# The front half of a two-layer block in an explicit per-operation order on each engine, and the expert stage with transposes and logits ahead of the choice

### What does this kernel compute?

```python
# A: masked attention of x over ctx, one head          (gate g_xattn[0])
x = x + tanh(g_xattn[0]) * softmax(mask(ln(x) @ ctx.T / 4)) @ ctx
# B: low-rank feed-forward, 128 -> 32 -> 512 -> 32 -> 128 (gate g_ffn[0])
x = x + tanh(g_ffn[0]) * (gelu(ln(x) @ U1 @ V1 + b1) @ U2 @ V2 + b2)
# C: 16-head attention over strided keys of ctx        (gate g_xattn[1])
x = x + tanh(g_xattn[1]) * (attend(ln(x) @ Wq.T, ctx @ Wk.T, ctx @ Wv.T) @ Wo.T + bo)
# D: 4-head self attention across the 32 batches, then 8 experts, top 1, with a capacity
n = ln(x);  y1 = ln1(n + mha(n))
y2 = ln2(y1 + gate * ((y1 @ w1[e] + b1[e]) @ w2[e] + b2[e]) if kept else y1)
x = x + tanh(g_ffn[1]) * y2
```

### Which lines change?

The step loop is gone from every engine. Each engine's front is written out, one operation after another, in an order that was computed from durations; the feed-forward stays in its low-rank form on both sides (`low_in`, `low_out`). Waits that came from the loop's bank rule (`job_before`) are written at the places where they apply, the score and probability semaphores are split by stage, `wcT` and `mbias` get buffers of their own, and residual and statistics are separate calls. The fourth `wc_job` and both `back_job`s move into the front, ahead of self attention, which waits for them. In the expert stage the four `hat_transposes` and the logits come with one expert before and one between them and the choice, instead of four.

```diff
-JOB banks by rule (job_bank, job_before)
+JOB_BANK = (4, 5, 7, 5, 4, 5, 7, 5, 4, 5, 4, 5, 4, 4)
...
-        wcT = vmT[:, 0:E * (P + 1)].rearrange("p (e n) -> p e n", e=E)
+        wcT = sb("wcT", [P, E, P + 1])
...
 TensorE, front (the whole loop over s replaced):
+            kt_job(0)
+            x_transposes(A, 0)
+            vt_job(0)
+            scores_a(0)
+            x_transposes(A, 1)
+            kt_job(1)
+            scores_a(1)
...
+            prob_transposes(0, 2)
+            x_transposes(B, 0)
+            prob_values(0, 2)
+            low_in_proj(0)
+            values_out(0)
+            prob_transposes(0, 3)
+            hidden(0, 0)
+            x_transposes(B, 1)
+            hidden(0, 1)
+            prob_values(0, 3)
...
+            hidden(2, 1)
+            ffn_out(0)
+            low_in_proj(3)
+            hidden(2, 2)
+            low_out_sums(1)
...
+            hidden(3, 3)
+            ffn_out(2)
+            low_out_sums(3)
+            query_c(0)
+            ffn_out(3)
+            scores_c(0)
+            x_transposes(C, 1)
+            vt_job(3)
...
+            prob_values(1, 3)
+            wc_half(2, 1)
+            keys_d(1)
+            wc_half(3, 0)
+            x_transposes(SA, 2)
+            query_d(1)
+            x_transposes(SA, 3)
+            keys_d(2)
+            query_d(2)
+            keys_d(3)
+            query_d(3)
+            wc_half(3, 1)
+            back_job(0)
+            back_job(1)
             pe.wait_ge(x3_ready, G)
-            pe.wait_ge(prep_taken, J_WC + 3)
+            pe.wait_ge(prep_taken, J_BACK + 2)
...
 TensorE, expert stage:
-            wc_job(3)
-            back_job(0)
             hat_transposes(0)
-            back_job(1)
             nc.tensor.transpose(ps[0:E, 5, 0:P], wcT[:, :, P], ident[:, :]).then_inc(c8_filled, 1)
+            expert(0)
             hat_transposes(1)
             logits(0)
+            hat_transposes(2)
+            logits(1)
+            hat_transposes(3)
+            logits(2)
+            logits(3).then_inc(lg_filled, 1)
             mm(ps[:, 5, P:2 * P], rep8[:, :, :].rearrange("e t f -> e (t f)"), c8[:, :]).then_inc(rep_filled, 1)
-            hat_transposes(2)
-            logits(1)
-            expert(0)
-            hat_transposes(3)
-            logits(2)
-            logits(3).then_inc(lg_filled, 1)
-            for i in range(1, 4):
-                expert(i)
+            expert(1)
             pe.wait_ge(chosen_ready, 1)
...
-            for i in range(4, G * E):
+            for i in range(2, G * E):
...
 VectorE, front (the loop replaced), around the feed-forward:
+            normalise(B, 2, x1, xn)
+            residual_a(3)
+            statistics(B, 3, x1)
+            normalise(B, 3, x1, xn)
+            residual_b(0)
+            statistics(C, 0, x2)
+            normalise(C, 0, x2, xn)
+            residual_b(1)
...
 GpSimd, end of the front:
+            rsqrt(C, 1)
+            pool.wait_ge(low_out_filled, G)
+            zero_keys(0)
+            rsqrt(C, 2)
+            mask_heads(kmT, J_KT, 2)
+            rsqrt(C, 3)
+            mask_heads(vmT, J_VT, 3)
+            zero_keys(1)
+            zero_keys(2)
+            zero_keys(3)
+            mask_heads(kmT, J_KT, 3)
+            rsqrt(SA, 0)
```

More of the change, by code:

```diff
@@ L157, in program @@
         mrow = hT[0:1, 0, :].bitcast(I32)
-        mbias = hT[0:1, 1, 0:NB * KEYS // 2].bitcast(BF16)
+        mbias = sb("mbias", [1, NB * KEYS], BF16)
         qcT = ctxT
@@ L218, in program @@
         vo_filled = sem("vo_filled")
[L219 to L222, removed]
+        negmax_ready, prob_a, prob_c, shifted, exped, x1_ready, x3_ready = (
+            sem(n) for n in ("negmax_ready", "prob_a", "prob_c", "shifted", "exped", "x1_ready", "x3_ready"))
+        score_filled, probT_filled, probT_ready, pv_filled = (
+            [sem(f"{n}{k}") for k in "ac"] for n in ("score_filled", "probT_filled", "probT_ready", "pv_filled"))
         low_in_filled, low_in_ready, low_out_filled, low_out_ready = (
@@ L318, in _ @@
             sp.wait_ge(stored, 16 * G)
[L322 to L327, removed]
         @block.gpsimd
@@ L381, in self_base @@
                                         ALU.add).then_inc(xr_ready, 1)
-            for g in range(G):
-                rsqrt(A, g)
             after(nc.gpsimd.memset(head_mask[:, :], 1.0))
@@ L390, in _ @@
                                           base=HD0 - 1, pattern=[[HD0, H0]], channel_multiplier=-1))
+            rsqrt(A, 0)
+            rsqrt(A, 1)
+            rsqrt(A, 2)
+            rsqrt(A, 3)
+            mask_heads(kmT, J_KT, 0)
+            mask_heads(kmT, J_KT, 1)
+            mask_heads(vmT, J_VT, 0)
+            pool.wait_ge(gates_ready, 1)
+            pool.wait_ge(ld_b2, 16)
+            after(nc.gpsimd.tensor_scalar(b2g[:, :], b2g[:, :], gates[:, 2:3], None, ALU.mult))
+            add_b2(0)
@@ L391, in _ @@
+            rsqrt(B, 0)
+            add_b2(1)
             pool.wait_ge(ld_bo, 16)
             nc.gpsimd.tensor_scalar(bo16[:, :], bo16[:, :], 1.0 / H0, None, ALU.mult).then_inc(bo_ready, 1)
[L393 to L421, removed]
@@ new lines, in _ @@
+            rsqrt(B, 1)
+            add_b2(2)
+            mask_heads(vmT, J_VT, 1)
+            rsqrt(B, 2)
+            rsqrt(B, 3)
+            add_b2(3)
+            rsqrt(C, 0)
+            mask_heads(vmT, J_VT, 2)
+            rsqrt(C, 1)
[8 more added lines that the diff above has]
+            zero_keys(3)
@@ L422, in _ @@
+            mask_heads(kmT, J_KT, 3)
+            rsqrt(SA, 0)
+            rsqrt(SA, 1)
+            rsqrt(SA, 2)
+            pool.wait_ge(ld_bc, 16 * 5)
+            nc.gpsimd.tensor_scalar(l2gb[:, :], l2gb[:, :], gates[:, 3:4], None, ALU.mult).then_inc(moe_const, 1)
+            after(nc.gpsimd.tensor_scalar(l2bb[:, :], l2bb[:, :], gates[:, 3:4], None, ALU.mult))
+            rsqrt(SA, 3)
             nc.gpsimd.tensor_copy(identb[:, :], ident[:, :]).then_inc(moe_const, 1)
@@ L461, in job @@
             def job(j):
-                return ps[:, job_bank(j), :]
+                return ps[:, JOB_BANK[j], :]
             def take_wc(i):
@@ L495, in take_probT @@
             def take_probT(k, g):
-                act.wait_ge(probT_filled, k * G + g + 1)
+                act.wait_ge(probT_filled[k], g + 1)
                 nc.scalar.activation(probT[:, g, :, :], ps[:, g, 0:2 * P].rearrange("p (i q) -> p i q", i=2),
-                                     ACT.Copy).then_inc(probT_ready, 1)
+                                     ACT.Copy).then_inc(probT_ready[k], 1)
             def take_low_in(g):
                 act.wait_ge(low_in_filled, g + 1)
+                if g >= 2:
+                    act.wait_ge(h_filled, (g - 1) * FC)
                 nc.scalar.activation(low_in[g % 2][:, :], ps[:, g, :], ACT.Copy).then_inc(low_in_ready, 1)
@@ L526, in exp_c, with take_qc, take_queries @@
                 nc.scalar.activation(v, v, ACT.Exp, scale=SCALE_C).then_inc(exped, 1)
[L528 to L532, removed]
+            def take_qc(g):
+                act.wait_ge(qc_filled, g + 1)
+                nc.scalar.activation(qcT[:, g * GT:(g + 1) * GT], ps[:, g, :], ACT.Identity,
+                                     bias=col[:, BQ:BQ + 1], scale=1.0).then_inc(qc_ready, 1)
+            def take_queries(g):
+                act.wait_ge(qd_filled, g + 1)
+                act.wait_ge(norm_ready[C], G)
+                nc.scalar.activation(qdT[:, :, 8 * g:8 * g + 8], ps[:, g, :].rearrange("p (n l) -> p n l", n=N),
+                                     ACT.Identity, bias=col[:, IPB:IPB + 1], scale=1.0).then_inc(qd_ready, 1)
             def take_key_blocks(g):
@@ L565, in _ @@
             take_kt(0)
+            take_xT(A, 0)
             take_vt(0)
[L567 to L608, removed]
@@ new lines, in _ @@
+            take_xT(A, 1)
+            exp_a(0)
+            take_kt(1)
+            take_probT(0, 0)
+            take_vt(1)
+            exp_a(1)
+            take_xT(A, 2)
+            take_kt(2)
+            take_probT(0, 1)
+            take_vt(2)
+            take_xT(A, 3)
+            exp_a(2)
+            take_kt(3)
+            take_probT(0, 2)
+            take_xT(B, 0)
+            exp_a(3)
+            take_low_in(0)
+            take_probT(0, 3)
+            gelu(0, 0)
+            take_xT(B, 1)
@@ new lines, in _ @@
+            gelu(0, 1)
+            gelu(0, 2)
+            take_low_in(1)
+            gelu(0, 3)
+            take_xT(B, 2)
+            gelu(1, 0)
+            gelu(1, 1)
+            gelu(1, 2)
+            take_low_in(2)
+            take_low_out(0)
+            gelu(1, 3)
+            take_xT(B, 3)
+            gelu(2, 0)
+            gelu(2, 1)
+            take_low_in(3)
+            gelu(2, 2)
+            take_low_out(1)
+            gelu(2, 3)
+            gelu(3, 0)
+            gelu(3, 1)
@@ new lines, in _ @@
+            gelu(3, 2)
+            take_low_out(2)
+            take_xT(C, 0)
```

(307 more changed lines are left out.)

133 lines of the change are left out of this document (5 added, 128 removed).

### Where does the old version spend its time?

One profiled execution on the slowest core, in us unless ns is written; L12 is line 12 of the kernel. 1 busy time (PEld: TensorE's weight loads), 2 busy tenths in 40 slices (PEclk: granted clock), 3 DMA queues, 4 the chain that ended last, 5 costly groups with the idle time before them and its releaser, 6 DMA issues.

```text
span 203.9 us, 3643 instructions
## 1 busy us (share of the span) xinstructions
PE 158.1 (78%) x1332; PEld 119.5 (59%) x1332; DVE 136.8 (67%) x492; ACT 87.9 (43%) x185; POOL 74.6 (37%) x87
## 2 busy tenths in 40 slices
PE   0599576999977975649767956689599999999930
PEld 0254333554525444347553945588499999999920
DVE  1696792475755777999633999459603198779794
ACT  2168628346561733234777337806630203332300
POOL 1442245046194409541185042907200002051752
PEclk9999975599996997979999995559955799999995
DMA  5999930000000000000000000000000000001031
GB/s 129 327 340 379 407 117 0 0 3 0 0 0 2 5 0 0 0 0 3 0 0 0 5 3 0 0 3 0 3 0 0 0 3 0 3 3 51 0 103 51
DMA packets 6035, 9.90 MB, mean 49 GB/s; under 512 B 889, under 2 KB 3841, under 8 KB 5761
## 3 DMA queue, kind: packets, MB, share of 16 engines
q1 hardware_dynamic: 5730, 9.67, 13.9%
q10 hardware_dynamic: 288, 0.01, 0.1%
HBM read 8.63 MB, written 1.05 MB: 47 GB/s over the span
## 4 chain that ended last, share of the span: by engine, by line
PE 31%; DVE 24%; issue 15%; POOL 14%; ACT 6%; DMA 4%; SPq 4%; POOLq 0%; DVEq 0%
PE ps L659 29%; DVE xn L1035 5%; POOL rstd L348 5%; DMA bo<-in_bo 4%; DVE stats L1023 3%; ACT hT L540 3%; POOL x L367 2%; PE ps L670 2%; POOL vmT L362 2%; DVE mv L1027 2%; ACT ctxv L492 2%; DVE x L1241 1%; DVE ctxT L1194 1%; ACT xT L550 1%; SPq L283 1%
## 5 line engine op out<-in xcount | busy, mean ns | idle before, releaser
L348 POOL TENSOR_TENSOR rstd<-veps,minus_half 128x4 f32<-128x4 f32 x19 | 19.8, 1043 | 54.7 <-DVE veps L1030 54.7
L659 PE MATMUL ps<-wc,ctxT 128*128 128x128 f32 x256 | 34.0, 296 | 0.0
L659 PEld LDWEIGHTS ps<-wc,ctxT 128*128 128x128 f32 x256 | 32.5, 209 | 0.5
L1035 DVE TENSOR_SCALAR xn<-x,mv,rstd 128x128 f32<-128x128 f32 x64 | 20.6, 430 | 11.7 <-POOL rstd L348 11.7
L1292 DVE COPY_PREDICATED vmT<-kept,ps 128x256 f32<-128x256 int16 x56 | 20.3, 438 | 5.9 <-PE ps L659 4.8
L1023 DVE BATCH_NORM_STATS2 stats<-x 128x6 f32<-128x128 f32 x96 | 20.9, 280 | 5.0 <-DMA x<-in_x 4.3
L354 POOL TENSOR_TENSOR rstd<-veps,minus_half 128x4 f32<-128x4 f32 x5 | 5.1, 1028 | 44.7 <-DVE veps L1030 44.7
L670 PE MATMUL ps<-ident,xn 128*128 128x128 f32 x64 | 11.8, 313 | 9.2 <-DVE xn L1035 9.2
L670 PEld LDWEIGHTS ps<-ident,xn 128*128 128x128 f32 x64 | 8.2, 157 | 15.9 <-DVE xn L1035 12.4
L481 ACT ACTIVATE ctxv<-x,nmr,rstd 128x128 f32<-128x128 f32 x20 | 8.2, 485 | 15.7 <-POOL nmr L356 15.7
L659 PE MATMUL ps<-ctxT,wT 128*128 128x512 f32 x16 | 9.2, 706 | 7.4 <-DMA wT<-in_xattn_w 7.4
(11 more groups left out here) (147 smaller groups left out, 325.3 us busy)
## 6 DMA issues: line engine op xcount, KB each, us to landing
w1T<-in_w1b SPq DMA_DIRECT2D x1, 2064.0 KB, 12.9
w2s<-in_w SPq DMA_DIRECT2D x1, 2048.0 KB, 17.3
x<-in_x SPq DMA_DIRECT2D x4, 256.0 KB, 4.8
ctxT<-in_ctx_cols SPq DMA_DIRECT2D x4, 256.0 KB, 6.4
ctxv<-in_ctx SPq DMA_DIRECT2D x4, 256.0 KB, 6.9
out<-xn SPq DMA_DIRECT2D x4, 256.0 KB, 2.3
wT<-in_xattn_w SPq DMA_DIRECT2D x1, 256.0 KB, 5.1
ffw<-in_ffn_w SPq DMA_DIRECT2D x1, 256.0 KB, 6.7
```

Source lines behind the costliest of these rows:

```text
L348: nc.gpsimd.tensor_tensor(rstd[:, grp(g)], veps[:, grp(g)], minus_half[:, :], ALU.pow).then_inc(rstd_ready[s], 1)
L659: return nc.tensor.matmul(o, lhsT, rhs, start=start, stop=stop)
L1035: ins = nc.vector.tensor_scalar(dst[:, t, :], src[:, t, :], mv[:, t, 0:1], rstd[:, t:t + 1], ALU.subtract, ALU.mult)
```

### How long did it take before?

| | before |
|---|---|
| median of 2 runs | 208.58 us (205.32 to 211.84) |
| profiled execution | 205.59 us |
| span of its trace | 203.9 us |
| mean granted TensorE clock | 0.861 |
| busy: TensorE, VectorE, ScalarE, GpSimd | 158.1, 136.8, 87.9, 74.6 us |
| first operation of self attention's softmax part (VectorE `take_values`) | 113.40 us |
| end of the last LN1 statistics | 143.92 us |
| choice made (`kept`) | 161.72 us |

### What was predicted before the run?

No engine bounds the front, only badly aligned chains; TensorE saturates the expert stage. Front: 58 + 3 + about 8 = 69 us, not 84; with 1 us from experts, 16 off 205.6, some given back: 191.5 us, between 185 and 199.

### What happened to the run time?

Change in run time: +2.2%.

| | before | changed |
|---|---|---|
| runs, median | 10 runs, 211.31 us (204.28 to 211.84) | 11 runs, 213.16 us (208.30 to 221.79) |
| ratio to before | | 1.0221, 95% interval 1.0113 to 1.033 |
| profiled execution, span | 205.59, 203.9 us | 216.52, 213.6 us |
| mean granted TensorE clock | 0.861 | 0.828 |
| first `take_values` (end of the front) | 113.40 us | 123.56 us |

Both kernels have quicker and slower executions; the ratio compares the quicker ones, and the traced execution of the changed kernel is a slower one (its quickest took 208.3 us). By the ratio the change made the kernel slower, by 1 to 3%.

A forecast was written before the change was run, and what follows sets the result against it.

The forecast's parts named there:

- About 8 us of remaining losses: In the front: 8 us beside TensorE's work, for the start of the feed-forward and the serial end ahead of self attention.
- the serial end of the front: Product, copy, transpose and copy in series ahead of self attention, counted within about 8 us of losses.
- Nearly full from 25 us on, at the full clock: In the front: TensorE nearly full from 25 us, at full clock where it had 0.59 between 30 and 44 us.
- strongest way to the other side: Front: late input stalls the order, feed-forward at half clock loses 15 us, serial transposes add 2; about 208 us, slower 0.04.
- 15 were forecast: Front, between 30 and 114 us: 69 us instead of 84, so 15 us less.
- 1 us was forecast: Expert stage: 1 us less for the expert moved ahead of the second transposes, with TensorE saturated from 147 to 196 us.

### Why was the prediction wrong?

The forecast was 191.5 us; the changed kernel took 213.16 us (median of 11), 2.2% more than before by the ratio.

- **Main cause.** The change took away GpSimd's waits for finished normalisations (VectorE's scaling step, four 128x128 tiles to a group), and put its head masks, additions of b2 and zeroing of the key blocks beside them. A group of four takes 1.11 us alone; in the changed kernel's first trace four groups took 4.30, 2.17, 3.02 and 2.05 us in the first 45 us, one 2.06 us at 64 us, and two groups together 8.70 us at 77 us. With GpSimd's order alone put right, and the change's orders on all other engines kept, the kernel took 188.52 us in place of 214.67 us on the same chip: 26 us (24.6 between the quickest runs), more than the whole distance from the forecast. About half of that is the length of the collisions themselves (near 13.7 us), and about half the half clock in the feed-forward that mostly came with them (11 to 13 us), as told below. The kernel before has such waits in GpSimd's loop, on `norm_ready[B]` and `norm_ready[C]`, and its trace showed what they guard against, since the one group that ran beside the zeroing took 3.79 us there; the forecast did not speak of GpSimd at all.

  The Trainium skill's "SBUF — State Buffer", section "SBUF: two separate sides", says that VectorE's two-port operations and GpSimd share one pair of ports, which is locked for a whole instruction. The trace agrees that they exclude each other: a normalisation of 341 ns lasted up to 1427 ns beside GpSimd's masks of 1.3 to 1.4 us each, up to 4774 ns beside the zeroing, and at most 346 ns where GpSimd waited for it. The 4774 ns are more than any one GpSimd instruction beside it (at most 1.94 us), so this one was held through several in a row; that the normalisation is a two-port operation no run shows.

- **"About 8 us of remaining losses."** This is the term that failed: it held the start of the feed-forward and the serial end of the front, and nothing for two engines slowing each other. Beyond 1.11 us for each four, the collisions of the first 45 us come to 3.2 + 1.1 + 1.9 + 0.9 = 7.1 us and the later ones to 0.9 + 6.6 = 7.5 us. Three traces that all have the half clock in the feed-forward (0.50, 0.61 and 0.62 from 34.6 to 61 us) bear this out: their spans are 213.6 us with all collisions, 205.6 us without the early ones and 199.9 us without any, so near 13.7 us go with the collisions' own length. With only the late part of GpSimd's order put right the kernel took 208.25 us, 6.4 us less by the medians and 4.0 us less between the quickest runs.

- **"Nearly full from 25 us on, at the full clock."** TensorE was to be that. Full it was, 26.37 of 26.40 us from 34.6 to 61 us, but at a granted clock of 0.50 (the 1.2 GHz level), and this is the second step that failed. With the hidden products taking 128 rows in place of 32 (which gives other values), and nothing else changed, the same stretch ran at 1.00 and the kernel took 201.44 us: the half clock cost 13.2 us by the medians, 11.2 between the quickest runs. The forecast named the half clock through the packed feed-forward as its strongest way to the other side, with 208 us, and gave slower a chance of 0.04. It took a stall on a late input for the cause. TensorE did pause behind late rows, 2.07 us at 18.7 us (by way of the row maxima and the exponentials) and 0.97 us at 33.7 us, but with the 128 rows such pauses (2.15 and 0.97 us) were still there and the feed-forward ran at 1.00, and in a run with GpSimd's order put right no wait of TensorE was above 0.30 us from 18 to 30 us and the clock still fell. So in these traces a pause is neither enough nor needed for the half clock there.

- **Collisions and clock hang together, but not fully settled.** Putting right only the early part of GpSimd's order (up to the last addition of b2) gave 194.24 us, 20.4 us less (17.5 between the quickest runs). Its direct length is 7 to 8 us; the rest fits the 11 to 13 us of the clock. Both traced executions with the early part put right had the half clock all the same (0.61 from 34.6 to 61 us, and 0.62), while the seven other runs of the nine show mean clocks of 0.90 to 0.92 or, with the whole order, 0.92 to 0.94. Where the feed-forward is known to run at 1.00 and no collision is left, the mean is 0.93; the 15 runs of the changed kernel have 0.80 to 0.86, and four with only the late part put right 0.85. So the early collisions make the fall of the clock far more frequent or longer; that the seven runs keep the full clock through the feed-forward is argued from those means, as none of them was traced, and why an undisturbed run sometimes falls stays open.

- **What held, and what was luck.** Without the collisions the kernel took 188.52 us, and with the full clock made sure as well, by the 128 rows, 186.88 us (ratio to before 0.9155), near the forecast 191.5. The parts fit less well than the sum: in the trace with both, the front ended at 100.7 us in place of 113.4, 12.7 us earlier where 15 were forecast, and the expert stage behind LN1 took 53.6 us in place of 60.0 where 1 us was forecast, at a clock of 0.92 there in place of 0.84. In the changed kernel itself that stage took 58.9 us, the 1 us expected, though the choice stood 13.4 us after the last LN1 statistics in place of 17.8. The serial end of the front took 3.7 us (last key block at 118.66 us, self attention's first product at 122.33).

### What carries over to other kernels?

When an order is computed from durations, check that they hold for operations run side by side: here 341 ns became 4774 ns beside GpSimd's work, and waits that look like leftovers of an old loop kept the two apart. Compare the mean of a group with its median and longest (645, 341 and 4774 ns) before believing that an engine is slow by its own work. After moving TensorE's work together, read the granted clock of the stretch, since 26.4 us busy at 0.50 hold the work of 13.2 us at 1.00.

### What did the runs show of the hardware that was not expected?

- TensorE stayed at the half clock for 26.4 us in which it was busy without a gap (and for 38 us in another trace of the same kernel), and had 1.00 in the same stretch when the hidden products used 128 rows and so gave other values; what the chip looks at for this the runs don't tell.
- GpSimd's zeroing of the key blocks, a write without an input, held the normalisations up as its masks did: eight took 8.70 us while the zeroing ran for 5.43 us of them, and one of them took 4774 ns, longer than any one of the zeroing instructions (1.80 to 1.94 us).
- The clock spreads the times of one kernel widely: 208.3 to 221.8 us at mean clocks of 0.863 down to 0.798 for the changed kernel, and 186.68 to 187.15 us where the full clock was made sure.
